# A decoder block on one core: the stack of q and k parts built by DMA inside SBUF, and a new order of work

## The chip, the cores and the metric

The kernel runs on one core of a Trainium2 chip, as one program. The metric is the time of one execution in microseconds of the device; several executions give a median. Beside it stands one execution taken with the hardware profiler: its trace covers a span that is a little shorter than the time of that execution.

## The reference

The input is x (4 sequences of 256 tokens, 256 channels) and a context of 4 x 256 x 128. Three stages are added to x, one after the other:

```python
x = x + attn(layernorm(x), Wq, Wk, Wv, Wo, bo)       # 16 heads of 16, 4 key groups, causal, window of 128
x = x + mamba(ctx, z=layernorm(x), ...)              # conv, scan over 256 steps with 16 states a channel, gate
x = x + ffn(layernorm(x), w1, g1, w2, g2, w3, g3)    # ternary weights, 8-bit activations, width 1024
```

For this case the first stage matters. `Q = layernorm(x) @ Wq` gives 256 columns, head h owning columns 16h to 16h+15; `K = layernorm(x) @ Wk` gives 64 columns, group g owning 16g to 16g+15. Scores are q times k over 16 channels, masked, then a softmax. The scan of the second stage, `state = state * dA + dBu`, reads only the context for its inputs and so can run beside the attention; only its gate needs the attention's result.

## The kernel before, in words

**Precision by parts.** A float32 value is split into three bf16 parts: `q_parts[0]` is q rounded, part 1 is what is left, rounded, part 2 the rest of that. A score is the sum of six products of parts, named by `Q_PARTS = (0, 0, 0, 1, 1, 2)` and `K_PARTS = (0, 1, 2, 0, 1, 0)`. To get them in one matmul, the six pairs are stacked on the contraction: slot s takes partitions 16s to 16s+15, and `q_st[half]` holds there, for each of 16 heads, part `Q_PARTS[s]` of 16 channels; `k_st` holds part `K_PARTS[s]` for 4 groups. A half is two sequences, 512 tokens. q leaves TensorE with (head, channel) on 128 partitions in two blocks, so the values must change partitions.

**The steps around it.** All steps have a name, an index (sequence, half or tile) and for some a chunk. `qkv` (half): TensorE writes q in two banks, k in one, v in one; ScalarE copies part 0 (`q1_ok`), VectorE subtracts it. `qk2` (half): ScalarE makes part 1 (`q2_ok`), GpSimd part 2 (`q3_ok`). `qkd` (half): SP writes the three q and three k parts to DRAM. `qks` (half): SP waits until all six have landed (`scr_w`) and loads twelve pieces back, each onto 16 partitions (`st_ok`). `smax` (sequence, chunk): TensorE computes the scores for the row maxima, three banks a chunk, and VectorE reduces them; its first chunk waits for `st_ok`. `msplit`, `maxT`, `mrow`: the maxima are split, transposed by TensorE, copied by ScalarE, written to DRAM by SP and read back into rows 96 to 98 of the stack. `probs` (sequence, group): scores again, now less the maximum, and Exp on ScalarE.

Beside them run `conv` (context convolution and Silu), `xproj`, `dt`, `dtl`, `dtw`, `dtu` (the step sizes), `dT` (a transpose), and 32 scan steps n: `diag` (GpSimd), `dbu` (TensorE), `decays` (four Exp on ScalarE), `scan` (two on VectorE), `cmul` (two on GpSimd), `sum` (TensorE into `y_acc`). SP loads C for scan n+3 at its step `scan` n, once `cmul` n-1 is done. `ln1`, `ln1x` normalise x; `xb` adds the bias to x on GpSimd and, at index 0, waits until the whole of x is normalised. `wld`, `wsum`, `wq` load a feed-forward weight, average it and make it ternary: `wld` 0 is issued after the first `dtu`, and `wld` 1 and 2 make SP wait for the last `wq` step on VectorE before them. `ff...` are the steps of the feed-forward.

**What sets the order.** Every engine takes its steps in the order of a number: `PLACE[kind]` gives a start per index (in units of scan steps), `LAG[(kind, engine)]` shifts a kind on one engine, `SCAN_LAG` places the six parts of scan step n at n plus a lag, and `order_of(engine)` sorts. TensorE's four ring banks are handed out in that order too. There are no priorities at run time: an engine that waits in one step holds all steps behind it. One DMA queue, that of SP, carries the transfers of `qkd`, `qks`, `mrow`, C, the weights and the results, in the order of their issue.

The first steps of the orders that matter here, as the tables give them (index behind the name, chunk behind the point):

```
TensorE  conv0 xproj0 xT0 dt0 qkv0 conv1 dT0 dbu0 wsum0 xT1 conv2 dbu1 conv3 dbu2 smax0.0 sum0 xproj1 smax0.1 dbu3
         sum1 dt1 smax0.2 dbu4 smax0.3 qkv1 sum2 dbu5 maxT0 xproj2 sum3 smax1.0 ... dbu7 smax1.3 sum5 dT1 probs0.0
ScalarE  conv0 aneg0 xproj0 xT0 dt0 dtl0 qkv0 qk20 dT0 conv1 wsum0 decays0 xT1 decays1 decays2 conv2 decays3 conv3
VectorE  conv0 ln10 ln1x0 dtw0 dtu0 qkv0 ln11 ln1x1 scan0 wsum0 scan1 wq0.0 wq0.1 scan2 smax0.0 wq0.2 smax0.1 wq0.3
GpSimd   ln10 diag0 qk20 ln11 diag1 diag2 diag3 cmul0 diag4 wq0.0 wq0.1 cmul1 wq0.2 diag5 wq0.3 cmul2 ... xb0
SP       xproj0 dt0 wld0 qkd0 qks0 scan0 scan1 wld1 scan2 xproj1 scan3 maxT0 mrow0 scan4 scan5 xproj2 scan6 qkd1
```

Lines of the profile: 1004 is the helper of all matmuls, 406 and 407 the stack loads, 591 the decays, 902 the scan, 502 `cmul`, 866 the maxima, 609 to 623 the parts on ScalarE, 483 part 2 on GpSimd, 630 `conv`, 802 `ln1x`, 510 `xb`, 1029 the skip term of `y_acc`.

Of the kernel before, what the change touches and what calls it, by code (L numbers as in the profile page):

```python
# [59 lines left out]
STACK = len(Q_PARTS) * DH  # L60

# [37 lines left out]
    "probs": ([7.149, 10.74, 15.002, 18.826], 0.836),
    "pv": ([10.019, 13.65, 18.264, 22.696], 0),  # L100
    "oT": ([12.154, 16.387, 19.13, 23.334], 0),
    "attT": ([13.056, 17.193, 20.015, 24.313], 0),
    "wo": ([13.971, 17.858, 20.793, 24.949], 0),
    "z": ([14.547, 18.557, 22.521, 27.247], 0),
    "zn": ([14.616, 18.156, 22.209, 27.545], 0),
    "gatey": ([8.212, 16.752, 25.947, 32.525], 0),
    "yT": ([16.735, 20.789, 25.714, 32.257], 0),
    "gate": ([16.607, 19.738, 25.8, 31.976], 0),
# [14 lines left out]
LAG = {  # L123
    ("wsum", "act"): -1.844, ("maxT", "act"): 0.198, ("ln1", "pool"): -5.487, ("ln1", "dve"): -4.582,
    ("qk2", "pool"): 1.043, ("zn", "act"): 1.412, ("attT", "act"): -0.141, ("xproj", "dve"): 0.9,
    ("maxT", "sp"): -1.422, ("conv", "pe"): -0.952, ("qkv", "act"): 0.642, ("z", "dve"): 0.092, ("oT", "dve"): 0.173,
    ("qkv", "dve"): 0.664, ("dt", "act"): 0.428, ("wsum", "pe"): -1.263, ("attT", "pe"): -0.023,
    ("ffE", "sp"): -0.664, ("zn", "dve"): 1.062, ("xproj", "sp"): -0.227, ("ffA", "pool"): -0.068,
    ("xT", "act"): 0.249, ("dtu", "pool"): 1.55, ("yT", "dve"): 0.051, ("oT", "pe"): -0.209, ("xproj", "act"): 0.026,
    ("ffE", "dve"): 0.634, ("qkv", "pe"): -0.028, ("dtw", "pool"): 0.043, ("pv", "pe"): 0.044, ("scan", "sp"): -0.433,  # L130
    ("wo", "dve"): 0.483, ("dtw", "dve"): -15.497, ("dT", "act"): -0.529, ("dt", "sp"): 3.885, ("conv", "dve"): 0.653,
    ("gate", "dve"): 1.457, ("ffE", "pe"): 0.178, ("alpha", "dve"): 0.196, ("ffE", "act"): -0.147,
    ("qk2", "act"): 0.062, ("ffC", "pool"): 0.667, ("pv", "act"): 0.464, ("ffB", "pe"): -0.105, ("xT", "pe"): 0.189,
    ("wq", "pool"): -0.285, ("yT", "pe"): -0.249, ("wo", "pe"): 0.106, ("ffS", "act"): -0.315,
    ("xproj", "pe"): -0.353, ("smax", "dve"): 0.018, ("alpha", "act"): 1.059, ("scan", "dve"): 0.04,
    ("wsum", "dve"): -0.7, ("ffS", "pool"): 0.473, ("probs", "act"): -0.087, ("wq", "dve"): 0.202,
    ("probs", "pe"): 0.007, ("conv", "act"): 0.488, ("dT", "pe"): -0.354, ("gate", "pool"): 0.49,
    ("ffC", "pe"): -0.213, ("ffA", "dve"): -0.091, ("z", "pool"): 0.105, ("ffC", "dve"): 0.186, ("maxT", "pe"): 0.177,
    ("smax", "pe"): -0.235, ("dt", "pe"): 0.259, ("ffB", "act"): 0.057, ("ffC", "act"): -0.065,
}  # L140


# [1152 lines left out]
```

## Time and profile before

| what | value |
|---|---|
| median of 3 runs (lowest to highest) | 298.92 us (298.22 to 299.02) |
| the profiled execution, and its span | 298.04 us, 296.1 us |
| mean granted clock of TensorE | 0.953 |
| Wqkv, 384 KB: from issue (1.20 us) to landing | 4.5 us |
| C for one scan step, 256 KB: to landing, median | 3.9 us |
| VectorE, line 866, waits for TensorE: longest | 5.2 us |
| GpSimd, line 502, waits for VectorE's scans: total | 32.3 us |
| ScalarE's table loads | 26 of 1.28 us |

An engine's busy share is its time in instructions; waits and issuing are not in it. PE is TensorE, PEld its weight loads, DVE VectorE, ACT ScalarE, POOL GpSimd, SP the engine that issues most DMAs. "Issue" in the chain is time in which an engine waited for nothing that the profile shows, which can be a semaphore of a DMA. PEclk is the share of full clock that TensorE was granted.

### The profile page before, as it was taken

Reading aid. Unit: us, or ns where it says so; the run is one execution under the profiler, and the core shown is the slowest. Engines: PE = TensorE matmul, PEld = TensorE weight load, DVE = VectorE, ACT = ScalarE, POOL = GpSimd, SP = SyncE. Lnnn points to the kernel's source line nnn. Section 1 sums busy time; section 2 is a strip of 40 time slices with the busy share of each in tenths; the row PEclk is TensorE's granted clock in tenths of the full one; section 3 lists DMA queues with packets and bytes.
Section 4 is the critical chain, followed back from the end, with each engine's and each line's share of the span. In section 5 each row is a group of like instructions: output and inputs, shape, how many; then the busy total and the mean of one; then the engine's idle time right before and its main releaser. Section 6 shows DMA issues by size and latency. Waiting matters only on the chain.

```text
span 296.1 us, 4476 instructions
## 1 busy us (share of the span) xinstructions
PE 253.2 (86%) x1486; PEld 182.3 (62%) x1490; DVE 215.9 (73%) x397; ACT 201.1 (68%) x366; POOL 167.7 (57%) x185
## 2 busy tenths in 40 slices
PE   7589787499999999898999998898899959875645
PEld 7465675286677775576587765476748847574223
DVE  0235559258669883998899779789848897897980
ACT  2057799045485798579807996899589578936861
POOL 2020839307784982495819821969399668981420
PEclk9699999699999999999999999999999999979975
DMA  6906799706016999230301011101130203000001
GB/s 231 326 3 130 255 123 107 108 2 215 0 35 216 130 119 165 57 127 1 92 25 57 16 51 28 57 15 35 55 79 13 72 1 101 8 0 18 20 0 37
DMA packets 20425, 23.16 MB, mean 78 GB/s; under 512 B 1895, under 2 KB 19375, under 8 KB 20015
## 3 DMA queue, kind: packets, MB, share of 16 engines
q1 hardware_dynamic: 19388, 21.05, 32.5%
q10 hardware_dynamic: 1014, 1.83, 1.7%
q8 instruction: 12, 0.20, 0.3%
q14 instruction: 11, 0.09, 0.1%
HBM read 19.69 MB, written 3.18 MB: 77 GB/s over the span
## 4 chain that ended last, share of the span: by engine, by line
PE 61%; ACT 17%; DVE 10%; issue 8%; DMA 2%; SPq 0%; DVEq 0%; ACTq 0%
PE ring L1004 35%; PE d_bu L1004 15%; PE y_acc L1042 6%; ACT q_part L754 3%; ACT d_a L591 3%; ACT pt L689 3%; DVE s_t L902 2%; DMA pt<-in_convw 2%; PE ring L1237 2%; ACT q_half L748 1%; DVE ff_hmax L981 1%; ACT L591 1%; ACT L666 1%; DVE q_half L970 1%; DVE q_half L975 1%
## 5 line engine op out<-in xcount | busy, mean ns | idle before, releaser
L502 POOL TENSOR_TENSOR s_t<-s_t,c_sb 128x512 f32<-128x512 f32 x64 | 80.8, 1285 | 32.4 <-DVE s_t L902 32.3
L902 DVE TENSOR_TENSOR_SCAN s_t<-d_a,d_bu 128x512 f32<-128x512 f32 x64 | 74.3, 1204 | 7.5 <-ACT d_a L591 4.4
L1004 PE MATMUL d_bu<-diag,dtuT 128*128 128x256 f32 x256 | 61.7, 382 | 3.5 <-DVE s_t L902 2.9
L591 ACT ACTIVATE d_a<-dt_sb,a_neg 128x255 f32<-128x255 f32 x128 | 54.2, 505 | 0.1
L1004 PEld LDWEIGHTS d_bu<-diag,dtuT 128*128 128x128 f32 x256 | 46.5, 190 | 11.8 <-DVE s_t L902 4.0
L1004 PE MATMUL ring<-msk 128*128 128x512 bf16 x96 | 37.2, 387 | 8.2 <-issue 6.7
L866 DVE TENSOR_REDUCE m_neg<-ring 128x2 f32<-128x512 f32 (+1 forms) x48 | 30.1, 681 | 13.1 <-PE ring L1004 13.1
L1042 PE MATMUL y_acc<-id_f,s_t 128*128 128x128 f32 x256 | 34.9, 282 | 0.0
L1042 PEld LDWEIGHTS y_acc<-id_f,s_t 128*128 128x128 f32 x256 | 30.9, 147 | 4.1 <-issue 1.2
L689 ACT ACTIVATE pt<-ring 128x512 f32<-128x512 f32 x48 | 25.1, 602 | 7.8 <-PE ring L1004 7.7
L492 POOL TENSOR_SCALAR_AFFINE_SELECT diag<-bT 128x512 f32<-128x512 f32 x32 | 20.6, 647 | 3.2 <-ACT bT L636 3.2
L542 POOL TENSOR_TENSOR q_half<-q_half,g_sb 128x512 f32<-128x512 f32 x14 | 17.5, 1277 | 5.5 <-DVE q_half L970 5.5
L1004 PE MATMUL ring<-ctx_sb,pt 128*128 128x256 f32 x64 | 17.2, 428 | 4.0 <-DVE pt L786 4.0
L1004 PEld LDWEIGHTS ring<-msk 128*128 128x128 bf16 x96 | 9.7, 101 | 15.8 <-issue 9.3
L1004 PE MATMUL ring<-k_st,q_half 96*128 96x128 bf16 (+1 forms) x128 | 19.2, 254 | 0.0
L1004 PE MATMUL ring<-q_half,k_st 99*128 99x512 bf16 x48 | 18.2, 380 | 0.0
L1004 PEld LDWEIGHTS ring<-ctx_sb,pt 128*128 128x128 f32 x64 | 13.7, 218 | 6.4 <-issue 4.1
L1004 PE MATMUL ring<-w_q,dt_sb 128*128 128x512 bf16 x60 | 14.8, 380 | 3.2 <-ACT dt_sb L723 1.9
L1004 PE MATMUL ring<-w_q,q_part 128*128 128x256 bf16 x64 | 9.9, 307 | 8.7 <-ACT q_part L754 8.7
L748 ACT ACTIVATE q_half<-q_half,round_sb,ff_hscale 128x1024 f32<-128x1024 f32 x8 | 10.0, 1244 | 10.5 <-DVE ff_hscale L991 10.5
L1004 PEld LDWEIGHTS ring<-k_st,q_half 96*128 96x128 bf16 x128 | 11.8, 102 | 7.4 <-issue 0.8
L515 POOL TENSOR_SCALAR nmr<-mv 128x2 f32<-128x2 f32 x4 | 0.9, 225 | 25.8 <-DVE mv L779 25.8
(158 smaller groups left out, 456.1 us busy)
## 6 DMA issues: line engine op xcount, KB each, us to landing
c_sb<-c_dram SPq DMA_DIRECT2D x32, 256.0 KB, 3.9
q_half<-q_parts_dram SPq DMA_DIRECT2D x12, 256.0 KB, 10.1
q_parts_dram<-q_part SPq DMA_DIRECT2D x6, 256.0 KB, 3.9
x_sb<-in_x SPq DMA_DIRECT2D x2, 512.0 KB, 11.5
wtmp<-in_w1T SPq DMA_DIRECT2D x1, 1024.0 KB, 5.4
wtmp<-in_w2T SPq DMA_DIRECT2D x1, 1024.0 KB, 4.8
wtmp<-in_w3T SPq DMA_DIRECT2D x1, 1024.0 KB, 7.1
out_dram<-x SPq DMA_DIRECT2D x8, 128.0 KB, 1.7
```

The costliest lines, as they stand in the source:

```text
L492: g.affine_select(diag[:, n % DIAG_SLOTS, :, :, :].rearrange("p j t c -> p (j t) c"), bT[:, b, row:row + UNITS, :].rearrange("p j (t o) -> ...
L502: g.tensor_tensor(s_t[:, i % STATE_SLOTS, :], s_t[:, i % STATE_SLOTS, :], c_sb[:, n % C_SLOTS, :], ALU.mult).then_inc(cm_ok, 1)
L542: g.tensor_tensor(hg_sb[:, t % 2, cs], h_sb[:, t % 2, cs], g3_sb[:, cs], ALU.mult).then_inc(f_hg, 1)
L591: s.activation(d_a[:, i % 4, j * SEQ + 1:(j + 1) * SEQ], dt_sb[:, k, b * SEQ + 1:(b + 1) * SEQ], ACT.Exp, scale=a_neg[:, k * STATE + row + ...
L689: s.activation(pt[:, 3 * g + i, :], bank(("p", b, g, i))[:, :], ACT.Exp, scale=0.25).then_inc(freed["act"], 1)
L748: s.activation(hg, hg, ACT.Identity, scale=f_hi[:, t:t + 1], bias=round_sb[:, 0:1]).then_inc(f_q3, 1)
L754: s.activation(hT[:, 4 * i:4 * i + 4, :], bank(("hT", t, i))[:, :].rearrange("p (k t) -> p k t", k=4), ACT.Identity, bias=round_sb[:, 1:2] ...
L866: v.tensor_reduce(m_neg[:, q, h:h + nh], bk[:, :].rearrange("p (h k) -> p h k", h=nh), AX.X, ALU.max, negate=True).then_inc(freed["dve"], 1)
L902: v.tensor_tensor_scan(s_t[:, i % STATE_SLOTS, :], d_a[:, i % 4, :], d_bu[:, i % DBU_SLOTS, :], 0.0, ALU.mult, ALU.add).then_inc(scan_ok, 1)
L1004: return nc.tensor.matmul(o, w, m, start=first, stop=last)
L1042: last = nc.tensor.matmul(y_acc[:, t * D + k * P:t * D + (k + 1) * P], s_t[:, i % STATE_SLOTS, j * SEQ + t * P:j * SEQ + (t + 1) * P], id_ ...
L1237: last = nc.tensor.transpose(bk[:, k * P:(k + 1) * P], hg_sb[:, t % 2, (4 * i + k) * P:(4 * i + k + 1) * P], id_f[:, :])
```

## The change

The DRAM tensors of the parts are gone. Each stack piece is one DMA from the part in SBUF to the stack in SBUF. For that a destination partition (one channel) must read consecutive source partitions, so the channel has to be the slow index on the source partitions: Wq's and Wk's columns are put in the order (channel, head) within each block of 128, which holds the even or the odd heads, and (channel, group) for K. The weights are loaded into a scratch area (in `q_half[0]`, not used yet) and copied into that order by four ScalarE instructions before its first step; TensorE waits for those (`wqkv_ok`) instead of for the load. Step `qkd` now sends what part 0 needs (three q and three k pieces) when part 0 is ready, then what part 1 needs (two and two); step `qks` sends the last q and k piece. A semaphore for each part takes the place of `scr_w` and `st_ok`.

The tables `PLACE`, `SCAN_LAG` and `LAG` have new numbers, and with them every engine a new order. The first steps:

```
TensorE  conv0 xproj0 xT0 dt0 conv1 qkv0 conv2 dT0 xproj1 xT1 conv3 wsum0 dbu0 dbu1 dt1 dbu2 qkv1 sum0 smax0.0 dbu3
         smax0.1 sum1 smax0.2 dbu4 xproj2 sum2 smax0.3 dbu5 maxT0 dt2 smax1.0 ... xproj3 smax1.2 dT1 sum4 smax1.3 dbu7 probs0.0
ScalarE  conv0 aneg0 xproj0 xT0 dt0 dtl0 conv1 qkv0 qk20 dT0 conv2 xproj1 xT1 wsum0 decays0 decays1 conv3 dt1 decays2
VectorE  conv0 ln10 ln1x0 dtw0 dtu0 ln11 qkv0 ln1x1 wsum0 scan0 scan1 wq0.0 wq0.1 wq0.2 wq0.3 scan2 qkv1 smax0.0
GpSimd   ln10 ln11 xb0 xb1 qk20 diag0 diag1 diag2 diag3 wq0.0 wq0.1 wq0.2 wq0.3 cmul0 dtw1 diag4 cmul1 diag5 cmul2 qk21
SP       xproj0 dt0 wld0 qkd0 xproj1 qks0 wld1 scan0 scan1 scan2 qkd1 maxT0 xproj2 scan3 scan4 mrow0 xproj3 qks1
```

On VectorE `dtu2` stands before `scan8` now, after it before. From `sum31` on the orders differ in `yT3`, which stands behind `sum31` on TensorE and not ahead of it, and in `zn3` on ScalarE, which stands behind `decays31` and not ahead of `decays30`.

```diff
@@ -58,6 +58,7 @@
 Q_PARTS = (0, 0, 0, 1, 1, 2)
 K_PARTS = (0, 1, 2, 0, 1, 0)
 STACK = len(Q_PARTS) * DH
+STACK_LOADS = [16 * (Q_PARTS.count(i) + K_PARTS.count(i)) for i in range(3)]
 assert WINDOW == P
@@ -72,71 +73,71 @@
...
-    "conv": ([-25.242, -2.733, 1.056, 2.019], 0),
...
-    "ln1x": ([-18.696, -0.531], 0),
...
-    "qkv": ([-5.238, 3.72], 0),
...
-    "qkd": ([-5.536, 5.834], 0),
-    "qks": ([-2.869, 7.483], 0),
...
-    "dtu": ([-7.746, 5.406, 9.41, 12.37], 0),
...
-    "xb": ([4.466, 11.626, 14.23, 16.637], 0),
-    "wld": ([-8.29, 1.142, 10.702], 0),
...
-    "wq": ([1.343, 9.021, 13.145], 0.38),
...
-    "smax": ([2.042, 5.17, 10.311, 13.684], 0.581),
...
+    "conv": ([-86.908, -15.736, -5.574, 5.705], 0.0),
...
+    "ln1x": ([-23.68, -11.864], 0.0),
...
+    "qkv": ([-17.619, 1.539], 0.0),
...
+    "qkd": ([-13.431, 0.431], 0.0),
+    "qks": ([-9.12, 3.361], 0.0),
...
+    "dtu": ([-21.892, 4.745, 7.24, 12.873], 0.0),
...
+    "xb": ([-29.181, -21.689, 9.192, 9.529], 0.0),
+    "wld": ([-22.778, -4.918, 7.266], 0.0),
...
+    "wq": ([0.716, 8.283, 13.922], 0.02),
...
+    "smax": ([2.59, 4.918, 10.491, 13.748], 0.637),
...
-SCAN_LAG = {"diag": -2.946, "dbu": -0.585, "decays": -0.932, "scan": 0, "cmul": 0.689, "sum": 1.886}
+SCAN_LAG = {"diag": -3.136, "dbu": -0.548, "decays": -0.515, "scan": 0.0, "cmul": 0.475, "sum": 1.923}
...
-    ("wsum", "act"): -1.844, ("maxT", "act"): 0.198, ("ln1", "pool"): -5.487, ("ln1", "dve"): -4.582,
...
-    ("wo", "dve"): 0.483, ("dtw", "dve"): -15.497, ("dT", "act"): -0.529, ("dt", "sp"): 3.885, ("conv", "dve"): 0.653,
...
+    ("ffS", "pool"): 0.831, ("gate", "pool"): 0.478, ("ln1", "pool"): -30.085, ("qk2", "pool"): 0.416,
+    ("wq", "pool"): -0.53, ("z", "pool"): -0.074, ("dt", "sp"): -9.228, ("ffE", "sp"): 2.047, ("maxT", "sp"): -3.66,
...
@@ -218,8 +219,6 @@
-        q_dram = nc.dram_tensor("q_parts_dram", (3, D, NT * P), BF16).ap()
-        k_dram = nc.dram_tensor("k_parts_dram", (3, GROUPS * DH, NT * P), BF16).ap()
@@ -304,6 +303,7 @@
+        wqkv_rows = fb[:, 0:KD * 384].rearrange("p (k c) -> p k c", k=KD)
@@ -315,6 +315,7 @@
+        wqkv_ok = sem("wqkv_in_columns_by_d")
@@ -324,7 +325,7 @@
-        scr_w, st_ok = sem("parts_in_dram"), sem("stack_ready")
+        stacked = [sem(f"part{i + 1}_stacked") for i in range(3)]
@@ -389,22 +390,27 @@
                              .to_broadcast([P, 1, UNITS, SEQ]))\
                   .then_inc(c_ld[n % C_SLOTS], 16)
+            def stack_part(hf, i):
+
+                cols = slice(hf * BANK, (hf + 1) * BANK)
+                for s in range(len(Q_PARTS)):
+                    if Q_PARTS[s] == i:
+                        sp.dma_start(q_st[hf][DH * s:DH * (s + 1), :, :].rearrange("d (h m) t -> d h (m t)", m=2),
+                                     q_parts[i][:, :, :].rearrange("p m t -> p (m t)")).then_inc(stacked[i], 16)
+                    if K_PARTS[s] == i:
+                        sp.dma_start(k_st[DH * s:DH * (s + 1), :, cols],
+                                     k_parts[i]).then_inc(stacked[i], 16)
+
             for step in order_of("sp"):
                 kind, *a = step
                 if kind == "qkd":
-                    hc = slice(a[0] * BANK, (a[0] + 1) * BANK)
-                    for i, ready in enumerate((q1_ok, q2_ok, q3_ok)):
+                    for i, ready in enumerate((q1_ok, q2_ok)):
                         sp.wait_ge(ready, 3 * (a[0] + 1))
-                        sp.dma_start(q_dram[i, :, hc].rearrange("(m p) t -> p m t", m=2), q_parts[i][:, :, :]).then_inc(scr_w, 16)
-                        sp.dma_start(k_dram[i, :, hc], k_parts[i]).then_inc(scr_w, 16)
+                        stack_part(a[0], i)
                 if kind == "qks":
-                    hc = slice(a[0] * BANK, (a[0] + 1) * BANK)
-                    sp.wait_ge(scr_w, 16 * 6 * (a[0] + 1))
-                    for s in range(len(Q_PARTS)):
-                        rows = slice(DH * s, DH * (s + 1))
-                        sp.dma_start(q_st[a[0]][rows, :, :], q_dram[Q_PARTS[s], :, hc].rearrange("(h d) t -> d h t", d=DH)).then_inc(st_ok, 16)
-                        sp.dma_start(k_st[rows, :, hc], k_dram[K_PARTS[s], :, hc].rearrange("(g d) t -> d g t", d=DH)).then_inc(st_ok, 16)
+                    sp.wait_ge(q3_ok, 3 * (a[0] + 1))
+                    stack_part(a[0], 2)
                 if kind == "maxT":
                     b = a[0]
                     bc = slice(b * SEQ, (b + 1) * SEQ)
@@ -473,7 +479,7 @@
-                        pool.wait_ge(scr_w, 16 * 6)
+                        pool.wait_ge(stacked[2], STACK_LOADS[2])
@@ -565,7 +571,7 @@
-            act.dma_start(wqkv_sb[:, :, :], wqkv).then_inc(ld_qkv, 16)
+            act.dma_start(wqkv_rows, wqkv).then_inc(ld_qkv, 16)
@@ -577,6 +583,14 @@
+
+            act.wait_ge(ld_qkv, 16)
+            for k in range(KD):
+                s.activation(wqkv_sb[:, k, 0:D].rearrange("p (m d h) -> p m d h", m=2, d=DH),
+                             wqkv_rows[:, k, 0:D].rearrange("p (h m d) -> p m d h", m=2, d=DH), ACT.Copy).then_inc(wqkv_ok, 1)
+            s.activation(wqkv_sb[:, :, D:320].rearrange("p k (d g) -> p k d g", d=DH),
+                         wqkv_rows[:, :, D:320].rearrange("p k (g d) -> p k d g", d=DH), ACT.Copy).then_inc(wqkv_ok, 1)
+            s.activation(wqkv_sb[:, :, 320:384], wqkv_rows[:, :, 320:384], ACT.Copy).then_inc(wqkv_ok, 1)
@@ -604,7 +618,7 @@
-                            act.wait_ge(scr_w, 16 * 6)
+                            act.wait_ge(stacked[0], STACK_LOADS[0])
@@ -615,6 +629,8 @@
+                    if hf == 1:
+                        act.wait_ge(stacked[1], STACK_LOADS[1])
@@ -684,7 +700,8 @@
-                        act.wait_ge(scr_w, 16 * 12)
+                        for i in range(3):
+                            act.wait_ge(stacked[i], 2 * STACK_LOADS[i])
@@ -1081,7 +1098,7 @@
-                    pe.wait_ge(ld_qkv, 16)
+                    pe.wait_ge(wqkv_ok, KD + 2)
@@ -1123,7 +1140,8 @@
-                        pe.wait_ge(st_ok, 16 * 12 * (b // 2 + 1))
+                        for i in range(3):
+                            pe.wait_ge(stacked[i], STACK_LOADS[i] * (b // HALF + 1))
```

## Rows read from the trace of the kernel before

**Rows 1.** The page, parts 1 and 4: busy time by engine, the chain by engine

```profile
PE 253.2 (86%) x1486; PEld 182.3 (62%) x1490; DVE 215.9 (73%) x397; ACT 201.1 (68%) x366; POOL 167.7 (57%) x185
...
PE 61%; ACT 17%; DVE 10%; issue 8%; DMA 2%; SPq 0%; DVEq 0%; ACTq 0%
```

**Rows 2.** The chain in order of time: start us, us, what

```profile
35.99 2.09 issue
...
49.73 6.48 issue
```

**Rows 3.** Timeline of SP's queue, first and last stack load: start us, us, engine, line

```profile
36.16 0.34 SPq L406 DMA_DIRECT2D q_half<-q_parts_dram  x1
...
41.34 0.45 SPq L407 DMA_DIRECT2D k_st<-k_parts_dram  x1
```

**Rows 4.** Tile k_st from 25 to 70 us: its transfers from issue to landing

```profile
DMA to landing us min/median/max: 4.8/10.0/14.8
```

**Rows 5.** Table by stretches: PE, PEld, DVE, ACT, POOL busy; clock, DMA share, GB/s

```profile
30.00:34.00 4.00, 3.31 (x19) 2.68 (x17) 1.85 (x9) 1.97 (x5) 3.59 (x4) 1.00 0.98 351
38.00:54.00 16.00, 11.65 (x58) 10.05 (x58) 10.91 (x13) 14.35 (x26) 12.19 (x13) 0.98 1.17 108
```

**Rows 6.** The same table for other stretches

```profile
56.20:60.20 4.00, 3.99 (x22) 3.17 (x23) 2.58 (x5) 0.00 (x0) 0.00 (x0) 0.50 0.14 48
56.20:97.70 41.50, 41.49 (x251) 30.00 (x252) 29.88 (x47) 20.36 (x42) 21.42 (x19) 0.95 0.27 91
40.20:97.70 57.50, 51.02 (x296) 38.03 (x295) 40.79 (x60) 32.53 (x65) 33.79 (x32) 0.94 0.52 99
...
111.70:200.00 88.30, 83.03 (x531) 56.04 (x530) 74.87 (x141) 68.74 (x129) 51.70 (x55) 1.00 0.22 57
200.00:262.70 62.70, 54.29 (x338) 41.55 (x341) 52.65 (x93) 49.64 (x89) 49.77 (x52) 0.99 0.15 43
```

**Rows 7.** Timeline of TensorE: start us, us, line, operation, idle before

```profile
21.87 5.56 PE L1004 MATMUL ring<-shared8k,wqkv_sb 128*128 128x512 f32 x12
27.36 2.00 PE L1004 MATMUL ring<-wqkv_sb,shared8k 128*128 128x64 f32 x16
29.20 3.67 PE L1004 MATMUL ring<-ctx_sb,pt 128*128 128x256 f32 x16
...
56.21 0.58 PE L1004 MATMUL ring<-msk 128*128 128x512 bf16 x1 [6.48 <-issue]
...
58.73 1.82 PE L1029 MATMUL y_acc<-skip_w,u_sb 128*128 128x128 f32 x8
...
63.25 0.38 PE L1004 MATMUL ring<-msk 128*128 128x512 bf16 x1
...
97.70 0.38 PE L1004 MATMUL ring<-msk 128*128 128x512 bf16 x1
```

**Rows 8.** The page, part 6: tile<-source, KB, us to landing

```profile
wtmp<-in_w1T SPq DMA_DIRECT2D x1, 1024.0 KB, 5.4
```

**Rows 9.** Timeline of ScalarE

```profile
17.00 0.84 ACT L630 ACTIVATE u_sb<-ring,chan_sb 128x256 f32<-128x256 f32 x2 [10.69 <-PE ring L1004]
...
26.11 1.06 ACT L609 ACTIVATE q_part<-ring 128x512 bf16<-128x512 f32 x2
...
33.96 1.28 ACT L630 ACT_TABLE_LOAD   x1
```

**Rows 10.** Timeline of VectorE

```profile
35.15 2.31 DVE L802 TENSOR_SCALAR pt<-x_sb,mv,rstd 128x256 f32<-128x256 f32 x4 [3.29 <-POOL rstd L473]
40.23 2.33 DVE L902 TENSOR_TENSOR_SCAN s_t<-d_a,d_bu 128x512 f32<-128x512 f32 x2 [2.77 <-ACT d_a L591]
```

**Rows 11.** Timeline of GpSimd

```profile
30.38 2.27 POOL L483 TENSOR_TENSOR q_part<-attn_sb,q_part 128x512 bf16<-128x512 f32 x2 [9.21 <-ACT q_part L621]
...
74.71 1.27 POOL L510 TENSOR_TENSOR x_sb<-x_sb,bo_sb 128x512 f32<-128x512 f32 x1
```

**Rows 12.** Table by stretches, the fullest 20 us of VectorE (third pair)

```profile
120.00:140.00 20.00, 18.64 (x115) 13.13 (x113) 19.13 (x36) 15.04 (x27) 14.04 (x13) 1.00 0.21 67
```

More of the change, by code:

```diff
@@ L99 @@
[L99 to L108, printed above, removed]
@@ L118 @@
-    "ffE": ([21.522, 21.945, 26.729, 27.162, 34.224, 36.002, 46.08, 81.548], 0),
-    "aneg": ([-21.518], 0),
+    "conv": ([-86.908, -15.736, -5.574, 5.705], 0.0),
+    "ln1": ([-44.466, -23.409], 0.0),
+    "ln1x": ([-23.68, -11.864], 0.0),
+    "xproj": ([-38.818, -6.975, 4.189, 6.208], 0.0),
+    "xT": ([-19.641, 1.984], 0.0),
+    "dt": ([-25.672, 0.632, 4.085, 9.216], 0.0),
+    "qkv": ([-17.619, 1.539], 0.0),
+    "qk2": ([-17.257, 2.227], 0.0),
+    "qkd": ([-13.431, 0.431], 0.0),
+    "qks": ([-9.12, 3.361], 0.0),
@@ new lines @@
+    "msplit": ([4.421, 9.189, 12.661, 15.609], 0.0),
+    "maxT": ([4.269, 9.448, 13.184, 18.608], 0.0),
+    "mrow": ([2.688, 6.489, 11.251, 15.507], 0.0),
+    "probs": ([6.582, 11.275, 15.541, 19.91], 0.607),
+    "pv": ([10.068, 14.698, 18.811, 23.201], 0.0),
+    "oT": ([10.905, 17.25, 20.553, 24.324], 0.0),
+    "attT": ([12.542, 18.831, 22.65, 27.684], 0.0),
+    "wo": ([14.018, 18.594, 22.114, 27.114], 0.0),
+    "z": ([14.482, 18.675, 22.928, 27.325], 0.0),
+    "zn": ([14.081, 18.354, 22.704, 29.281], 0.0),
@@ new lines @@
+    "gatey": ([9.696, 17.446, 25.947, 37.66], 0.0),
+    "yT": ([15.944, 20.503, 25.268, 35.337], 0.0),
+    "gate": ([15.823, 20.532, 26.074, 41.753], 0.0),
+    "ffA": ([17.244, 22.233, 27.379, 41.053, 44.975], 0.0),
+    "ffX": ([17.686, 22.515, 27.259, 41.04, 44.661], 0.0),
+    "ffQ": ([19.034, 23.099, 27.318, 44.096, 45.912], 0.0),
+    "ffB": ([18.929, 22.966, 28.107, 45.114, 52.899], 0.0),
+    "ffC": ([19.434, 19.784, 23.364, 23.631, 28.647, 28.686, 47.412, 65.403], 0.0),
+    "ffS": ([20.561, 23.877, 29.48, 59.725, 82.295], 0.0),
@@ L134 @@
[L134 to L138, printed above, removed]
@@ new lines @@
+    ("alpha", "act"): 1.359, ("attT", "act"): -1.042, ("conv", "act"): -4.868, ("dT", "act"): -0.308,
+    ("dt", "act"): 0.758, ("ffB", "act"): 0.731, ("ffC", "act"): 0.348, ("ffE", "act"): 0.44, ("ffS", "act"): 0.169,
+    ("maxT", "act"): 0.489, ("probs", "act"): 0.309, ("pv", "act"): -0.066, ("qk2", "act"): 1.249,
+    ("qkv", "act"): 1.067, ("wsum", "act"): -1.921, ("xT", "act"): -7.307, ("xproj", "act"): -0.213,
+    ("zn", "act"): 1.754, ("dtw", "pool"): 0.27, ("ffA", "pool"): -0.595, ("ffC", "pool"): 0.519,
@@ L140 @@
+    ("ffS", "pool"): 0.831, ("gate", "pool"): 0.478, ("ln1", "pool"): -30.085, ("qk2", "pool"): 0.416,
+    ("wq", "pool"): -0.53, ("z", "pool"): -0.074, ("dt", "sp"): -9.228, ("ffE", "sp"): 2.047, ("maxT", "sp"): -3.66,
+    ("scan", "sp"): -1.596, ("xproj", "sp"): -3.127,
 }
```

47 lines of the change are left out of this document (15 added, 32 removed), and 4 rows, old and new, of the table LAG.

## The prediction

> **What bounds the kernel now.** The page first: of the 296.1 us span TensorE is busy 86%, and the chain that ended last is TensorE for 61% [rows 1]. So TensorE paces the middle, and what can be won are the stretches in which it stands still or runs slowly. The chain of waits in order of time names two where the change is: 2.09 us at 35.99 and 6.48 us at 49.73, its longest time without work [rows 2]. The second ends with the first score matmul (56.21). That step waits for the mask loads, issued in the first 5 us, and for `st_ok`, the twelve loads from DRAM that build the stack of half 0. They are issued from 36.16 to 41.34 and take up to 14.8 us to land [rows 3, 4]. They are 6 x 256 KB and 6 x 64 KB, 1.97 MB; the table by stretches has the DMA engines full from 38 to 54 at 108 GB/s, so 18 us are plain transfer. The same engines moved 351 GB/s from 30 to 34, when most of it was w1T, over all partitions [rows 5]. The stretches also show a second cost: after the stall the granted clock is 0.50 (1.2 GHz) until 60.2 [rows 6]. Four us of slow work are 2.0 us of it at full clock; 1.26 of the 2.0 lie in the score step itself (2.52 us, 56.21 to 58.73) [rows 7]. From 56.2 to 97.7 TensorE has no gap (41.49 of 41.50) while VectorE is busy 29.9 [rows 6]: here TensorE paces. What follows the last scan, from some 262.7 on, is one serial chain over the last tiles whose order the new tables leave nearly alone.
>
> **The transfers.** Removed per half: six writes to DRAM, the wait for all of them, and the second hop. Kept: twelve stack transfers with the same destinations and bytes, but parts 1 and 2 leave as soon as each is ready, and a row of q is 2 KB instead of 1. SP issues 12 per half for 18, which it had time for anyway: 0. No row shows a transfer from SBUF to SBUF. Bounds: 5.6 us for a half at 351 GB/s, 18 at 108, 36 at half of that, if reading and writing got in each other's way. I take 108, the row with the same destinations. The Trainium skill, "SBUF — State Buffer", section "Door 1: The DMA port swizzle", says that a transfer's rate goes by how many of 16 ports its partitions reach, four neighbours to a port; 16 partitions reach four, with its 436 GB/s an estimate of 109. By that rule, the trace agrees with its 108. Then DRAM was never the limit, and leaving it out makes the transfers earlier and none faster; without the rule the 5.6 us end would be as likely. The sum stands for either up to 24 us.
>
> **The permutation on ScalarE.** Four copies, of 256 (twice), 128 and 128 elements a partition. A 512-wide copy takes 0.53 (two in 1.06), so 1.1 to 2.1 us, and 4.2 if strides doubled it. ScalarE idles 10.69 us before conv0 at 17.00, and TensorE first needs these weights at 21.87, later in the new order [rows 7, 9]. Wqkv lands 4.5 us after its issue at 1.2. Each value ends before 12: cost 0; uncovered it would be 1.1 to 4.2.
>
> **The new order up to the first score step.** I lay the durations of before along it (those not in a row are read the same way from the timeline). TensorE from 21.87: conv1 3.6 to 25.5; q, q, k of qkv0 5.5, banks full at 27.4, 29.2, 31.0; v 1.8 to 32.9 [rows 7]. ScalarE is free at 26.2, loads the Silu table 1.28, does conv1 0.84 to 28.3, copies q to 29.8, k to 31.6, v to 33.3, second parts to 35.1 [rows 9]. Part 1 is ready at 31.6 (28.1 before), part 2 at 35.1 (31.3). VectorE subtracts k to 32.3 and normalises the second half, 2.31, to 34.6 [rows 10]. GpSimd now has two bias additions ahead of qk2: 2 x 1.27 to 37.2, then 3.4 for part 3 to 40.6, diag0 to 41.2 [rows 11]. So every part is later than before, but only 2 of 12 transfers wait for the last. w1T, sent at 27.8, holds the queue until 33 [rows 8]; 1.64 MB go from 33 to 48, the last 0.33 MB to 51, landed by 53. Without the additions it would be 53 too.
> TensorE goes on: conv2, dT0, xproj1, xT1, conv3 to 43.4, each with its inputs there (xT1 wants 34.6). ScalarE: dT0 to 37.7, conv2 without a table load to 38.6, xproj1, xT1 to 41.0, wsum0 2.1 to 43.1, Exp table, first decays at 45.3. The first scan starts at 45.4 instead of 40.23 [rows 10]: 5.2 later. Those scans pace dbu1 and dbu2 to 50, qkv1 then gets its bank from conv3 (49.9) and takes 7.3 to 57.3, sum0 1.8, and the score step stands at 59. The stack landed at 53: slack 6.
> Before, the same work without the score step ends at 63.25 + 1.06 (dt1) + 7.3 (qkv1) - 2.52 = 69.1 [rows 7]. TensorE is 10.1 ahead, and 11.3 with the clock on the score step.
>
> **What limits it then.** The next common point is the first probs step, at 97.70 [rows 7]. The new order has xproj3 (1.9) before it and sum5 (0.9) after, so TensorE alone brings it to 97.7 - 11.3 + 1.0 = 87.4. VectorE did 40.79 us of work from 40.2 to there [rows 6]; dtu2 (2.06) comes before it now, so 42.9; from 45.4 without an idle moment, that ends at 88.3. Before, it waited 29% of the stretch. In its fullest 20 us it was busy 19.13, or 96% [rows 12]. At 95% the 42.9 take 45.2 and end at 90.6: 7.1 ahead of 97.7. This term I take; its bounds are 9.4 (VectorE without a pause, which comes after TensorE's 87.4) and 0 (rival B).
> Half 1: ten transfers (1.64 MB, 15 us) leave near 61, ahead of the maxima of sequence 0 and of C for scans 6 and 7. The maxima, ready near 74, land near 80; probs0 wants them at 90: hidden by 10. At wld1 SP waits for wq0 on VectorE (after scan1, to 53.1) before it loads C for scan 3, landed at 57; scan 3 comes past 60: hidden by 3, the thinnest cover.
>
> **The rest.** TensorE stands 5.3 us from 111.7 to 200 and 8.4 from there to 262.7 [rows 6]; the tables shuffle this and neither sign can be read off. Table loads of ScalarE fall from 26 to 24 by the order (conv1 and conv2 share one, dt1 spares another), 2.6 us on an engine that is not the bound: 0, with 3 to either side. Sum: the profiled execution took 298.04 (296.1 and 1.9 around it); less 7.1, 290.9. The median of the runs is 298.92, 0.9 above it, so the forecast is 291.8, its own range 288.5 to 295.
>
> **Rivals.** A, all of it: VectorE works from 45.4 on without a pause and the 9.4 arrive, 289.5, or 286.5 with 3 of the 13.7 us that TensorE stands later. For it: TensorE had no gap from 56.2 to 97.7. Against: no 20 us of VectorE reach 97%. 0.15.
> B, the late start of the scans eats it: VectorE keeps its waits, save the one of 5.2 us for the score matmul, but begins 5.2 later: 298.9. For it: the scans are one chain through four engines, for which GpSimd waited 32.3 us. Against: TensorE paced the stretch. With what the tables give or take later, 296 to 301. 0.18.
> C, slower: reading and writing SBUF in one transfer halves the rate. At 54 GB/s half 0 lands at 69; the score step at 59 waits 10, more than the 7.1. Half 1 then holds the queue 15 us longer, and the maxima land some 4 after probs0 wants them: 291.8 + 10 + 4 = 306. It decides from 1.97 MB in 59 - 33 - 2 = 24 us, 82 GB/s, down. For it: no row shows such a transfer. Against: if the destination is the limit, the source costs nothing. 0.12.
> That the change doesn't do what it says, a wait for the stack that stays because the last two transfers queue behind others, has 6 us to go and is within B.
>
> **How the numbers follow.** Forecast 0.55, A 0.15, B 0.18, C 0.12. A measurement of this kernel tells 0.3%, 0.9 us. Faster: 0.55 + 0.15 + 0.07 of B = 0.77; within: 0.06 of B; slower: 0.12 + 0.05 of B = 0.17. The range leaves out C and the far ends of A and B: 286.5 to 299.5.
>
> **What would show it.** Right: no wait of TensorE over 1 us at the first score step, which comes after qkv1 near 59; clock 1.00 there; stack transfers from 33 to 51 near 108 GB/s; first scan near 45; four copies before 12; first probs step near 90. Wrong: a score step that still waits (C); a first probs step near 97 (B); a lead at probs that is gone by the last scan, which would be the tables' order in the second half, the part that I could not price.

## The result and the profile after

The changed kernel takes 283.58 us (283.09 to 284.40, four runs) against 298.57 (298.05 to 299.02) for the kernel before on the same chip: a ratio of 0.950, 95% interval 0.947 to 0.953. Two more sets of runs of it, e12 and e16 below, stayed between 283.5 and 284.7. Now and then an execution runs at a lower granted clock and takes over 1.5% longer; where a set of e5 or e14 below has one, the median is that of the others and the odd time is named. The forecast was 291.8 with a range down to 286.5: right in direction, with half of the gain, and the time lies below the range.

The page of the kernel after, parts 1 and 4 (before: [rows 1]):

```profile
PE 250.3 (89%) x1486; PEld 180.4 (64%) x1490; DVE 214.7 (76%) x397; ACT 200.2 (71%) x368; POOL 166.6 (59%) x185
...
PE 66%; DVE 13%; ACT 10%; issue 6%; DMA 2%; POOL 1%; SPq 0%; DVEq 0%; ACTq 0%; POOLq 0%
```

Every engine does nearly the work of before. TensorE runs the same 1486 matmuls; its 2.9 us less lie in the places where it ran below full clock before (the first convolution, the first score step and what follows it). The span fell from 296.1 to 281.2, so the share of each engine rose. What went is waiting.

The timeline of ScalarE after, with the permutation, and then the table of stretches while the stack is sent (PE, PEld, DVE, ACT, POOL busy; clock, DMA share, GB/s; before: [rows 5]):

```profile
6.33 1.15 ACT L589 ACTIVATE wqkv_sb<-q_half 128x256 f32<-128x256 f32 x2
7.38 0.40 ACT L591 ACTIVATE wqkv_sb<-q_half 128x128 f32<-128x128 f32 x1
7.69 0.29 ACT L593 ACTIVATE wqkv_sb<-q_half 128x128 f32<-128x128 f32 x1
16.10 0.84 ACT L646 ACTIVATE u_sb<-ring,chan_sb 128x256 f32<-128x256 f32 x2 [8.12 <-PE ring L1021]
```

```profile
34.00:38.00 4.00, 4.00 (x26) 3.02 (x25) 0.00 (x0) 1.45 (x4) 4.00 (x5) 1.00 1.10 121
38.00:42.00 4.00, 4.00 (x23) 3.59 (x22) 0.00 (x0) 3.96 (x7) 3.02 (x5) 1.00 1.12 124
42.00:46.00 4.00, 4.00 (x20) 3.10 (x19) 2.90 (x6) 3.97 (x10) 2.98 (x5) 1.00 1.10 119
46.00:50.00 4.00, 4.00 (x15) 2.77 (x16) 3.90 (x8) 3.91 (x8) 2.18 (x2) 1.00 0.40 51
```

The copies take 1.6 us and end at 8.0, with 8.1 of ScalarE's idle time behind them. The stack of half 0 moves at 119 to 124 GB/s; by the last stretch's share of 0.40 the engines are done near 48. The last piece of q is issued at 39.27 and counted as landed 10.0 us later, at 49.3:

```profile
DMA to landing us min/median/max: 10.0/10.0/10.0
```

The timelines of TensorE and VectorE after (before: [rows 7, 10]):

```profile
56.02 1.11 PE L1046 MATMUL y_acc<-skip_w,u_sb 128*128 128x128 f32 x8
56.97 1.04 PE L1059 MATMUL y_acc<-id_f,s_t 128*128 128x128 f32 x8
57.84 0.38 PE L1021 MATMUL ring<-msk 128*128 128x512 bf16 x1
...
87.39 0.38 PE L1021 MATMUL ring<-msk 128*128 128x512 bf16 x1 [0.40 <-ACT dtuT L658]
```

```profile
43.58 4.55 DVE L919 TENSOR_TENSOR_SCAN s_t<-d_a,d_bu 128x512 f32<-128x512 f32 x4 [0.67 <-ACT d_a L605]
```

The first score step comes at 57.84 with no idle time ahead of it, and its first row takes 0.38 us at full clock, where that of before took 0.58 after 6.48 us of idling [rows 7]. The first probs step comes at 87.39 instead of 97.70. The table of stretches after, up to that step and from it to the last scan (247.2; 262.7 before), and then the second stretch in the kernel before (the first: [rows 6]):

```profile
43.60:87.40 43.80, 43.05 (x262) 30.83 (x261) 37.36 (x56) 33.23 (x65) 32.62 (x31) 1.00 0.68 120
87.40:247.20 159.80, 149.36 (x943) 106.50 (x946) 141.04 (x250) 126.13 (x236) 110.79 (x117) 1.00 0.16 49
97.70:262.70 165.00, 151.32 (x947) 107.51 (x948) 139.05 (x249) 130.84 (x243) 114.42 (x119) 1.00 0.28 58
```

So the 14.9 us of span divide in three: 10.3 by the first probs step (97.70 - 87.39); 5.2 from there to the last scan (165.0 us of stretch before, 159.8 after); and -0.6 behind it (33.4 before, 34.0 after). Of the 5.2, 3.2 are idle time of TensorE (165.00 - 151.32 = 13.7 before, 159.80 - 149.36 = 10.4 after) and 2.0 are TensorE work. Of these 2.0, 1.0 is the order: xproj3 (1.9) now lies ahead of the probs step, sum5 (0.9) behind it. The other 1.0 is spread over many groups, a few tenths each, and over what falls on either side of the two ends.

Below, two kernels are also compared by TensorE's lead, worked out from their traces: each matmul counts with the busy time that it adds (the median over the kernels), the whole program is 223 us of such work, and the lead at a point of work is the difference in the time at which it is reached. After over before it reads 3.9 us at 30 us of work, 12.1 at 40, 11.3 at 90 (about the first probs step), 13.5 at 120, 15.4 at 160 and 14.9 at 220. A single program's start varies by 1 to 2 us between executions (last section), so a small lead between two kernels of the same first order is read against theirs at 30 us of work.

### The profile page after: what moved, and what is told of

The parts are those of the page before. It is cut to its first block, busy times and chain, and to the rows that moved or that the text cites. A ratio compares the mean times of both kernels' runs of the same rounds, so it can differ in the third digit from the quotient of the medians.

```text
span 281.2 us, 4472 instructions
## 1 busy us (share of the span) xinstructions
PE 250.3 (89%) x1486; PEld 180.4 (64%) x1490; DVE 214.7 (76%) x397; ACT 200.2 (71%) x368; POOL 166.6 (59%) x185
## 4 chain that ended last, share of the span: by engine, by line
PE 66%; DVE 13%; ACT 10%; issue 6%; DMA 2%; POOL 1%; SPq 0%; DVEq 0%; ACTq 0%; POOLq 0%
PE ring L1021 39%; PE d_bu L1021 15%; PE y_acc L1059 6%; DVE s_t L919 3%; ACT q_part L771 3%; DMA pt<-in_convw 2%; DVE ff_hmax L998 1%; PE ring L1255 1%; ACT d_a L605 1%; DVE ff_down L1006 1%; DVE ff_hmax L1005 1%; PE ring L1236 1%; ACT L605 1%; ACT L682 1%; DVE q_half L992 1%
## 5 line engine op out<-in xcount | busy, mean ns | idle before, releaser
L1021 PE MATMUL ring<-msk 128*128 128x512 bf16 x96 | 36.5, 380 | 1.1 <-ACT attT L717 0.7
L1059 PEld LDWEIGHTS y_acc<-id_f,s_t 128*128 128x128 f32 x256 | 29.7, 143 | 8.5 <-POOL s_t L508 5.3
L1021 PE MATMUL ring<-ctx_sb,pt 128*128 128x256 f32 x64 | 16.4, 413 | 3.1 <-DVE pt L803 3.1
L987 DVE SCALAR_TENSOR_TENSOR q_half<-ring,ff_unscale,u_sb 128x512 f32<-128x512 f32 x16 | 11.6, 748 | 9.0 <-PE ring L1021 5.1
L1021 PE MATMUL ring<-k_st,q_half 96*128 96x128 bf16 (+1 forms) x128 | 18.4, 245 | 0.0
L1021 PE MATMUL ring<-w_q,dt_sb 128*128 128x512 bf16 x60 | 14.2, 379 | 3.6 <-ACT dt_sb L740 2.5
L1021 PEld LDWEIGHTS ring<-ctx_sb,pt 128*128 128x128 f32 x64 | 12.9, 207 | 5.7 <-issue 3.3
L771 ACT ACTIVATE q_part<-ring,round_sb 128x512 bf16<-128x512 f32 x16 | 10.2, 679 | 7.8 <-PE ring L1255 7.7
```

Source lines behind the costliest of these rows:

```text
L771: s.activation(hT[:, 4 * i:4 * i + 4, :], bank(("hT", t, i))[:, :].rearrange("p (k t) -> p k t", k=4), ACT.Identity, bias=round_sb[:, 1:2] ...
L987: v.scalar_tensor_tensor(h_sb[:, t % 2, cs], bk[:, :], f_al[:, t, 1:2], sl_sb[:, c, :], ALU.mult, ALU.mult).then_inc(freed["dve"], 1)
L1021: return nc.tensor.matmul(o, w, m, start=first, stop=last)
L1059: last = nc.tensor.matmul(y_acc[:, t * D + k * P:t * D + (k + 1) * P], s_t[:, i % STATE_SLOTS, j * SEQ + t * P:j * SEQ + (t + 1) * P], id_ ...
```

## Experiments

### The two parts of the change, each alone

e1 puts only the new tables into the kernel before:

```diff
-PLACE, SCAN_LAG, LAG = tables of before     # in before.py
+PLACE, SCAN_LAG, LAG = tables of after
```

> The kernel before with the new tables only; q and k still go through DRAM. Theory 1 (the order of work gives the gain; the direct transfers only make it possible): the last part is ready at 38.7 us as in the changed kernel, the write to DRAM and the 18 us of loads follow, so the stack lands at about 60 to 61, the first score step (57.8 in the changed kernel) waits some 3 us, and the median is 284 to 288. Rival (the direct transfers give the gain): near 295 or above, with the stack as the wait that stays.

Measured: 293.53 us (292.20 to 294.32) against 298.39; ratio 0.983 (0.979 to 0.986). The waits of its TensorE from 40 to 70 us (in total, times, longest):

```profile
PE ring L1004 <- issue: 4.7, 1, 4.7
```

The lead over before is 12.2 at 40 us of work, and 4.6 at 60, behind the first score step: with the new order this step comes before the loads from DRAM have landed, and the granted clock behind the wait is 0.50 (62 to 66 us), as in the kernel before. Theory 1, with 284 to 288, falls; the time is 1.5 below the rival's.

e2 is the changed kernel with the tables of before:

```diff
-PLACE, SCAN_LAG, LAG = tables of after      # in after.py
+PLACE, SCAN_LAG, LAG = tables of before
```

> The changed kernel with the old tables: direct transfers and the permutation, the old order. Theory 1: parts are ready at 28.1, 31.3 and 33.8 us, the transfers run from 33 to about 49 at 110 to 120 GB/s, so the wait of 6.5 us before the first score step shrinks to under 2 and the low clock behind it goes: 298.6 less 5 to 8, 291 to 294. Rival (transfers give the gain): 286 or less.

Measured: 294.56 us (291.63 to 294.73); ratio 0.983 (0.977 to 0.989). The idle time ahead of the first score step is 1.48 us, ended by a stack transfer, instead of 6.48; the lead is 6.5 at 40 us of work and 3.3 at the end (298.04 - 294.73). So the tables alone give 4.9 us, the direct transfers alone 3.8, and both together 15.0. Neither part carries the gain: they need each other.

### Which of the direct transfers counts

e15: under the new order, half 0 goes through DRAM and half 1 direct. e9b is the mirror image: half 1 through DRAM, half 0 direct.

```diff
+if kind == "qkd" and a[0] == 0:      # e9b: a[0] == 1
+    for i, ready in enumerate((q1_ok, q2_ok, q3_ok)):
+        ...                           # q and k part i to DRAM, counted by scr_w
+if kind == "qks" and a[0] == 0:
+    sp.wait_ge(scr_w, 96)
+    ...                               # twelve loads from DRAM to the stack
```

> The changed kernel with half 0 of q and k through DRAM (six writes as the parts are ready, then twelve loads), half 1 direct. Theory 'under the new order half 0's hop is what costs, for its landing is late for the first score step': the twelve loads leave some 3 us after part 3 (42) and land near 62, TensorE waits 4 to 5 us there and runs at 1.2 GHz behind it: 290 to 293 us. Rival 'the direct transfers gain only together': 286 to 288 us.

Measured: 290.84 us (289.80 to 291.59), with the changed kernel (e16) at 284.55 on the same chip: 6.3 us for half 0. Its TensorE at the first score step, and the table of stretches behind it:

```profile
63.78 0.52 PE L1036 MATMUL ring<-msk 128*128 128x512 bf16 x1 [4.65 <-issue]
64.10 0.63 PE L1036 MATMUL ring<-k_st,q_half 96*128 96x128 bf16 x4
```

```profile
58.00:62.00 4.00, 1.13 (x11) 0.89 (x9) 0.31 (x1) 3.98 (x8) 4.00 (x4) 1.00 1.25 121
62.00:66.00 4.00, 2.22 (x13) 1.47 (x14) 1.07 (x2) 0.81 (x2) 4.00 (x5) 0.73 0.91 326
66.00:70.00 4.00, 4.00 (x26) 3.17 (x24) 3.07 (x4) 0.00 (x0) 0.80 (x2) 0.84 1.11 216
```

A wait of 4.65 us, then matmuls of 0.63 us that take 0.39 at full clock: the lag behind the changed kernel is 1.1 us at 40 us of work, 7.6 at 60, and 7.6 at 220. It is all lost in this one place, and nothing later gives it back or adds to it.

> The changed kernel, but half 1 of q and k goes to DRAM part by part and comes back to the stack by twelve loads at its merge step, as before the change; half 0 goes direct. Unlike e9_half1_dram, ScalarE's wait ahead of the third group of probs is the one of before the change: on the writes to DRAM (long landed), not on the landing of the stack. Theory 'ScalarE's wait on the late landing cost the 10 us of e9': 284 to 286 us, no wait of 10 us at the copy pt. Rival 'the late burst delays the small loads of C behind it on the same queue': GpSimd's wait of 7.5 us for c_sb stays, and the time is 289 to 293 us.

Measured: 285.64 us (283.57 to 287.07), with the changed kernel (e12) at 284.27: 1.4 us for half 1, hardly more than the repeats differ. Its waits from 80 to 114 us, and its loads of C by tile (after: 3.1/4.1/5.4):

```profile
POOL s_t L523 <- DMA c_sb<-c_dram: 7.1, 1, 7.1
```

```profile
DMA to landing us min/median/max: 3.1/4.6/14.3
```

The rival named the wait rightly and its price wrongly: GpSimd stands 7.1 us for C, queued behind twelve stack loads, and TensorE's lag behind the changed kernel grows by 1.9 only, from 0.8 at 90 us of work to 2.7 at 100.

An earlier form of this kernel, e9, kept the changed kernel's wait of ScalarE ahead of the third group of probs:

```diff
-act.wait_ge(scr_w, 96)                      # e9b: parts are in DRAM
+act.wait_ge(stacked[i], 2 * STACK_LOADS[i]) # e9: stack has landed
```

> The changed kernel with half 1 through DRAM as before (six writes, one wait, twelve loads) and half 0 direct. The new order with both halves through DRAM took 293.5, 9.9 more than the changed kernel. Theory: about 5.5 of the 9.9 are the wait for half 0 and its low clock, and the rest comes from half 1, whose extra traffic holds up the maxima and C in the same queue: 287 to 288. Rival: half 1 has slack enough and costs nothing, 283.5 to 284.5.

Measured: 293.27 us (292.12 to 294.42), far above the theory's 287 to 288 and the rival's 284. The waits from 80 to 114 us:

```profile
DVE s_t L934 <- PE d_bu L1036: 11.1, 1, 11.1
ACT pt L721 <- DMA k_st<-k_parts_dram: 10.1, 1, 10.1
...
PE ring L1036 <- ACT pt L721: 7.7, 1, 7.7
POOL s_t L523 <- DMA c_sb<-c_dram: 7.5, 1, 7.5
```

The parts of k lie in the slots of `pt` that the third group of probs writes, so ScalarE must wait until they have been read. Read by a write to DRAM that is early; read by the stack transfer itself it is the landing, and with a late burst ScalarE stands 10.1 us and TensorE behind it. e9 against e9b is this wait alone. It costs 7.6 us by the medians, 8.6 by the ratios to the kernel before (0.986 and 0.957), for the two ran on different chips.

e10 and e11 stay direct and only gather the twelve transfers of one half in one lot, at SP's step `qks` of that half. For half 1 SP reaches this step at 82 us by its order, though part 3 is ready at 64.4 (GpSimd); the changed kernel sends its last two pieces there too:

```diff
-for i, ready in enumerate((q1_ok, q2_ok)):   # at qkd, as each part is ready
-    ...
+if a[0] == 1:                                # at qks; e11: a[0] == 0
+    for i in (0, 1): stack_part(a[0], i)
 stack_part(a[0], 2)
```

> The changed kernel with all twelve transfers of half 1 sent together at its merge step (about 82 us) instead of in three lots of four as the parts are ready; still from SBUF to SBUF, no DRAM. Theory 'what counts is when the transfers are sent, not the hop through DRAM': as e9_half1_dram, 291 to 294 us, with ScalarE waiting 8 to 10 us at the copy pt and GpSimd for c_sb. Rival 'the DRAM hop itself is dear': 284 to 286 us.

Measured: 291.92 us (290.43 to 294.18), 7.7 above e12. The waits from 80 to 114 us:

```profile
ACT pt L710 <- DMA q_half<-q_part: 8.2, 1, 8.2
...
PE ring L1025 <- ACT pt L710: 5.9, 1, 5.9
POOL s_t L512 <- DMA c_sb<-c_dram: 5.2, 1, 5.2
```

The loss of e9, without DRAM: what costs is a late burst with ScalarE waiting for its landing, and not the hop. The burst is late because of SP's place for `qks` 1; an earlier place was not tried.

> The changed kernel with half 0's twelve transfers sent together when its third part is ready (about 38.7 us) instead of in three lots. By the trace of the changed kernel's rate (some 120 GB/s, 2 MB) they land by 55 to 57 us, against the first score step at 57.8 us. Theory 'the last landing at 48 us leaves 10 us of slack, so the lots by themselves are worth nothing here': 283.5 to 285 us, no wait over 0.5 us before the first score step. Rival 'the early lots carry the gain': a wait of 2 us or more there and a low clock behind it, 286 to 290 us.

Measured: 284.37 us (283.67 to 285.37), 0.1 above e12, no wait at the first score step. For half 0 the three lots are worth nothing, but only just: the last piece lands at 60.2 (issued at 48.80, 11.4 us) and the step comes at 60.80. Leaving out the second hop is worth 6.3. Beside e15, which also sends half 0 in one lot, the hop can be split: the first transfer leaves 3.0 us later (counted from the same start), for it waits for the writes, and the 1.97 MB take 20.9 us from first issue to last landing (42.8 to 63.7) instead of 18.5 (41.7 to 60.2).

### The permutation and the clock at the start

e7 orders the columns of Wq and Wk in the layout in DRAM, so ScalarE copies nothing:

```diff
-act.dma_start(wqkv_rows, wqkv)     # then four copies into wqkv_sb
+act.dma_start(wqkv_sb[:, :, :], wqkv_permuted)
```

> The changed kernel without the four ScalarE copies: the columns of Wq and Wk lie in the permuted order already in DRAM and are loaded as before. Theory (the copies are hidden behind the loads of the start): no change, 283 to 284.5. Rival (they delay something at the start): 1.5 to 2 us less.

Measured: 284.56 us (283.66 to 285.05). The copies are hidden.

```diff
-WARM = 14
+WARM = 28
```

> The changed kernel with 28 instead of 14 idle matmuls at the start, so that TensorE is at work until the first convolution at 10.6 us and its clock does not fall before it. Theory: the first convolution takes 3.7 us instead of 5.4, but the steps behind it wait for x (loaded at 13.9) and its normalisation, so at most 1 us is won: 282.6 to 283.6. Rival: nothing, the idle matmuls end later and hold the convolution up.

Measured: 282.74 and 283.21 us, and at a lower mean clock 288.07 and 290.24. In the trace of the first the theory's step is there: the granted clock is 1.00 from 7 to 18 us and conv0 takes 3.69 us instead of 5.38. The two lower times are 0.4 to 1.8 us below the three medians of the changed kernel, the two others above all its runs. This is inconclusive, and no version to prefer.

### Where the order gives the rest

Each kernel takes the steps up to a point from one set of tables and those behind it from the other:

```diff
-return order_by(engine, tables of after)
+return ([s for s in order_by(engine, FIRST) if early(s)]
+        + [s for s in order_by(engine, SECOND) if not early(s)])
```

e3: new order up to the first probs step, old behind.

> The changed kernel with the new order for all steps up to the first probs step (scans 0 to 6) and the old order for all behind them. Theory 1: the lead of some 11 us at probs stays and the further 4 us are lost: 287 to 289. Rival (the later gain follows from the early lead by itself): 283.5 to 285.

Measured: 287.81 us (287.67 to 287.96), 3.3 to 4.2 above the changed kernel.

e4: the old order up to there, new behind.

> The changed kernel with the old order up to the first probs step and the new one behind. Theory 1: the gain of direct transfers alone (5 to 8) and the later 4 us: 287 to 290. Rival: as direct transfers alone, 291 to 294.

Measured: 294.34 us (293.60 to 295.32). A miss: the lead falls from 7.0 at 70 us of work to 1.3 at 90, for at the seam ScalarE gets xproj3, two table loads, the logarithm of dtl and a weight sum in a row ahead of probs. Behind it the new order brings the lead to 4.4 at the end (298.04 - 293.60).

e5, e13 and e14: the boundary at scans 14, 19 and 24.

> The changed kernel with the new order up to scan 14 and the old one behind. The kernel with the new order only up to the first probs step took 287.8, the changed one 283.6. Theory: the missing 4 us are won between scans 7 and 14, where the lead of TensorE's work grows from 11 to 15 us in the changed kernel, so this one takes 283.5 to 285. Rival (the gain is spread over the whole second half): 285.5 to 287.

> The changed kernel with its new order up to about scan 19 and the order of before behind it. With the boundary at the first probs step the time was 287.8 us, with it at scan 14 286.6, with the new order to the end 283.6 to 284.3. Theory 'the rest of the gain comes bit by bit as TensorE waits less in each tile': 285 to 286 us, about half of what e5 left. Rival 'the gain lies in one place, the overlap of the last tiles with the last scans behind scan 24': 286.5 to 287.5 us, as e5. Second rival 'it lies before scan 19': 283.5 to 284.5 us.

> The same with the boundary at about scan 24. Theory 'bit by bit': 284 to 285 us. Rival 'one place behind scan 24': 286.5 to 287.5 us.

Measured: 285.51 (285.28 to 287.69; a fourth at 290.10), 290.41 (288.60 to 292.20) and 287.51 us (285.41 to 289.61; a sixth at 289.97). For e5 this is the rival's range (285.5 to 287) and not the theory's. A later boundary should only help by any of the theories, and the one at scan 19 is the worst, outside every range written down. The seam brings waits of its own, as this one of TensorE in e13 (140 to 200 us), and e13 loses 6 us against the changed kernel between 140 and 160 us of work:

```profile
PE ring L1107 <- DMA q_half<-max_dram: 3.1, 1, 3.1
```

So the times of e13 and e14 don't say where the gain lies. The traces do, by matmuls that all kernels share: the first of the first probs step, and the first of `dbu` 17 and of `dbu` 31. The time between them (us), and how long TensorE stands idle in it:

| kernel | probs to dbu 17 | idle | dbu 17 to dbu 31 | idle |
|---|---|---|---|---|
| before | 65.4 | 2.5 | 94.2 | 8.9 |
| changed, e12, e16 (each) | 62.5 | 0.7 | 92.2 | 7.8 |
| e1, new tables, through DRAM | 63.9 | 1.8 | 92.2 | 7.3 |
| e3, seam at the probs step | 63.9 | 2.9 | 94.2 | 8.8 |
| e5, seam at scan 14 | 63.1 | 1.2 | 94.3 | 8.7 |
| e4, old to the probs step, then new | 68.2 | 4.4 | 92.3 | 7.3 |

The first of `dbu` 17 stands at 163.09 before and 149.93 after, that of `dbu` 31 at 257.33 and 242.16. So behind the first probs step the new order gives 2.9 us up to scan 17, of which 1.0 is xproj3 and sum5 and 1.8 idle time, and 2.0 from there to scan 31, of which 1.1 is idle time. The second gain is there in each kernel whose order behind scan 17 is the new one, and in none that has the old one.

> The changed kernel itself, beside the three above on the same chip, so that differences of a microsecond can be read: 283 to 284.5 us by both theories.

> The changed kernel itself on the same chip, for the differences: 283 to 284.5 us by every theory.

Measured: 284.27 us (283.51 to 284.53) and 284.55 us (283.71 to 284.70). They are what e9b to e11 and e13 to e15 are held against. No version tried is clearly faster than the changed one.

## Why the prediction was wrong, step by step

**The stall and the clock: right.** The wait of 6.48 us and the 2.0 of low clock are gone, and nothing is late in their place. The rate was forecast at 108 GB/s and is 119 to 124; so the last landing, forecast at 53, was at 49.3. The other rates named, 351 GB/s and half of 108, are out. The Trainium skill, "SBUF — State Buffer", section "Door 1: The DMA port swizzle", ties the rate to the ports that the partitions of a transfer reach, an estimate of 109 GB/s for four of 16; the measured 119 to 124 lie about 10% above it, so here the rule gives the size and is no upper limit.

**The permutation: right.** 1.6 us inside the 1.1 to 2.1, hidden (e7).

**The walk to the first score step: right within 2 us.** First scan 43.58 (forecast 45.4), score step 57.84 (59), slack 8.5 instead of 6. Of the 1.2 us at the score step 0.9 are conv0, 5.38 instead of 6.25 us by a better clock at the start, which is luck: in the repeat e12 the step comes at 59.23.

**What limits it then: the step that failed first.** The walk for TensorE alone gave 87.4 at the first probs step; it came at 87.39. That it fits to a hundredth is luck as well: the start is 0.9 early, and TensorE stands idle for 0.75 that the walk did not have; the repeats have 88.8 and 89.7. But the engine is the right one, and the prediction did not take it. It took VectorE, at 95% of 42.9 us of work from 45.4 on, which gave 90.6. VectorE's rows after are 37.36 us of work in 43.8, 85%, while TensorE is busy 43.05. The count was 5.5 us too high. Two of the groups of VectorE's lines up to the probs step, after and then before (busy us, mean ns; idle before):

```profile
L854 DVE TENSOR_SCALAR w_q<-wtmp 128x512 bf16<-128x512 f32 x4 | 1.7, 417 | 0.0
L855 DVE TENSOR_SCALAR w_q<-w_q 128x512 bf16<-128x512 bf16 x4 | 1.2, 294 | 0.1
```

```profile
L837 DVE TENSOR_SCALAR w_q<-wtmp 128x512 bf16<-128x512 f32 x4 | 2.7, 682 | 0.0
L838 DVE TENSOR_SCALAR w_q<-w_q 128x512 bf16<-128x512 bf16 x4 | 2.5, 626 | 0.1
```

These eight steps on w_q keep VectorE busy for 2.6 us instead of 5.2 (less than the groups' sums, for neighbours overlap a little). The third update of dt and dtu (2.1) was counted in because it stands before scan 8; but the probs step needs no scan 8, and the update comes behind it, at 89.86. The weight's mean and threshold (0.4) now lie ahead of the first scan, and the rest is small; the scans are seven in both, 16.4 and 16.2 us. With 37.4 us the same 95% would have ended at 84.7, ahead of TensorE's 87.4: the count made the wrong engine the limit. And the 95%, read from the fullest 20 us, was a ceiling laid on a stretch in which [rows 6] had VectorE at 72% (29.88 of 41.50) and TensorE without a gap. That row was the evidence, and it was left for a bound. The lead by the probs step: 7.1 forecast, 10.3 measured.

**Half 1: the cover was right, its reason too narrow.** Nothing waits (e9b, 1.4 us for the hop). But "hidden by 10" was worked out for the maxima alone. The thin cover was ScalarE's wait ahead of the third probs group, which the change moved from "in DRAM" to "landed in the stack", and which the prediction never mentions. Sent late it costs 7.7 us (e10); sent part by part the last landing is near 87 and the third group at 93.55, a cover of 6.

**The rest, 0 with 3 to either side: the second failed term.** It measured 4.6 (5.2 less 0.6). Of it 1.0 is xproj3 less sum5, work that the new order does ahead of the probs step: the prediction had this 1.0 in its walk and dropped it from the sum. Another 3.2 is idle time of TensorE that the new order spares, 1.8 of it before `dbu` 17. The new order brings it whenever the transfers stay direct (the table of intervals), and it is spread: no group of TensorE's waits from the probs step to the last scan shrinks by more than 1.2 us. Which single changes of place spare it stays open, as does a last 1.0 of TensorE work, a few tenths in each of many groups; 0.6 is lost behind the last scan.

**Rivals.** A, all of it, had the right sign for this error and stopped at 286.5, because it too put VectorE (88.3) behind TensorE (87.4). B (the late scans eat the gain) falls: the first scan came 3.4 us later than before and cost nothing, TensorE being the bound. C falls on the rate. The error in the gain, 7.8 us (14.9 measured, 7.1 forecast), is thus 3.2 at the probs step, of which 0.9 is the better start and 2.3 the VectorE term, and 4.6 from the rest.

## What to carry to other kernels

Where a row shows one engine without a gap over a whole stretch, walk that engine, and let another take over only if its counted work fits worse in the same stretch at the utilisation measured there, not at a ceiling from elsewhere. Each of two parts of a change can alone be worth a third of the gain or less (4.9 and 3.8 of 15.0): an order that brings a step forward pays only if its data come too, and the reverse. When a transfer replaces a write and a load, look for every wait that counted the write: it now waits for the landing. To find where an order gains, compare the time between instructions that both kernels share; a seam between two orders adds waits of its own.
